# Attention and mixture-of-experts rows on one core: all heads normalised by ScalarE, half-tile transposes behind the attention products, new row orders

## What was changed

ScalarE normalises all four heads, and VectorE's own `norm_probs` goes. The normalised tokens and the router weights are transposed as 64-row halves into two banks each, and the copies out of PSUM gather the halves. The banks are dealt out anew, and each engine's order within a row is another; TensorE's order as a whole is shown below, without its waits.

```diff
-        SC_BANK = (B[2], B[7], B[1], B[6])
-        PT_BANKS = (psum[:, 3:5], psum[:, 3:5])
-        Q_BANK = B[5]
+        SC_BANK = (B[7], B[6], B[0], B[3])
+        PT_BANKS = (psum[:, 4:6], psum[:, 1:3])
+        Q_BANK = B[7]
...
-        TT_BANK = B[4]
-        WT_BANK = B[7]
+        TT_BANKS = psum[:, 4:6]
+        WT_BANKS = psum[:, 0:2]
...
+        def halves(ap):
+
+            return ap.rearrange("p (t k j) -> p k t j", k=2, j=HALF)
+
+        def halves_of(pair):
+
+            return pair[:, :, 0:T * HALF].rearrange("p k (t j) -> p k t j", j=HALF)
...
-        PE_LAG, ACT_LAG, DVE_LAG, POOL_LAG, SP_LAG = 5, 4, 5, 6, 7
+        PE_LAG, ACT_LAG, DVE_LAG, POOL_LAG, SP_LAG = 4, 4, 5, 5, 7
...
-                    for t in range(T):
-                        mm = transpose(TT_BANK[:, t * P:(t + 1) * P], tn[:, (off - k) % 2, t])
+                    for t in range(T):
+                        for half in range(2):
+                            part = slice(half * HALF, (half + 1) * HALF)
+                            mm = nc.tensor.transpose(TT_BANKS[:, half, t * HALF:(t + 1) * HALF],
+                                                     tn[part, (off - k) % 2, t], ident[part, part])
...
-                    transpose(WT_BANK[:, 0:P], w3[:]).then_inc(wT_ready, 1)
+                    for half in range(2):
+                        part = slice(half * HALF, (half + 1) * HALF)
+                        mm = nc.tensor.transpose(WT_BANKS[:, half, 0:HALF], w3[part], ident[part, part])
+                    mm.then_inc(wT_ready, 1)
...
-                    nc.scalar.copy(tt[0][:, (off - k) % 2], TT_BANK[:, 0:L]).then_inc(tthi_s, 1)
+                    nc.scalar.copy(halves(tt[0][:, (off - k) % 2]), halves_of(TT_BANKS)).then_inc(tthi_s, 1)
...
-                def norm_probs(h, k):
-                    till(dve, rsum_s[h], n[k])
-                    for a in range(T):
-                        last = V.tensor_scalar(prob[:, (off - k) % 2, h, a], prob[:, (off - k) % 2, h, a],
-                                               rsum[:, (off - k) % 2, h, a:a + 1], None, ALU.mult)
-                    last.then_inc(prob_s[h], 1)
```

More of the change, by code:

```diff
@@ L74, in metaformer_kernel @@
         B = [psum[:, k] for k in range(8)]
-        SC_BANK = (B[2], B[7], B[1], B[6])
-        PT_BANKS = (psum[:, 3:5], psum[:, 3:5])
-        Q_BANK = B[5]
+        SC_BANK = (B[7], B[6], B[0], B[3])
+        PT_BANKS = (psum[:, 4:6], psum[:, 1:3])
+        Q_BANK = B[7]
         K_BANK = B[6]
[L80 to L83, removed]
-        TT_BANK = B[4]
-        WT_BANK = B[7]
[L86 to L89, removed]
+        U_BANK = B[2]
+        V_BANK = B[6]
+        AT_BANK = B[2]
+        WO_BANK = B[5]
+        TT_BANKS = psum[:, 4:6]
+        WT_BANKS = psum[:, 0:2]
+        WB_BANK = B[0]
+        EC_BANK = (B[1], B[4])
+        EA_BANK = (B[3], B[6])
+        EB_BANK = (B[0], B[7])
         ident = sb("ident", [P, P])
@@ L315, in group_tile @@
             return (xg[:, (off - lag) % 4, row, t], ln1[:, par, row, 0, t:t + 1], ln1[:, par, row, 1, t:t + 1])
-        FIRST_LOGITS = 0
-        FIRST_EXPERTS = 4
+        FIRST_LOGITS = 1
+        FIRST_EXPERTS = 3
         FIRST_OUTPUT = 3
-        PE_LAG, ACT_LAG, DVE_LAG, POOL_LAG, SP_LAG = 5, 4, 5, 6, 7
+        PE_LAG, ACT_LAG, DVE_LAG, POOL_LAG, SP_LAG = 4, 4, 5, 5, 7
         def drive2(eng, step, lag, peeled=0):
@@ L582, in tokens_transposed @@
                 def tokens_transposed(k):
-                    till(pe, tn_s, n[k])
+                    till_alone(pe, tn_s, n[k])
                     for t in range(T):
-                        mm = transpose(TT_BANK[:, t * P:(t + 1) * P], tn[:, (off - k) % 2, t])
+                        for half in range(2):
+                            part = slice(half * HALF, (half + 1) * HALF)
+                            mm = nc.tensor.transpose(TT_BANKS[:, half, t * HALF:(t + 1) * HALF],
+                                                     tn[part, (off - k) % 2, t], ident[part, part])
                     mm.then_inc(tt_ready, 1)
@@ L596, in weights_transposed @@
                     till(pe, w3hi_s, n[k])
-                    till(pe, w3lo_s, n[k])
-                    transpose(WT_BANK[:, 0:P], w3[:]).then_inc(wT_ready, 1)
+                    till_alone(pe, w3lo_s, n[k])
+                    for half in range(2):
+                        part = slice(half * HALF, (half + 1) * HALF)
+                        mm = nc.tensor.transpose(WT_BANKS[:, half, 0:HALF], w3[part], ident[part, part])
+                    mm.then_inc(wT_ready, 1)
                 def weighted_biases(k):
@@ L611, in step2 @@
                 if on[3]:
[L612 to L625, removed]
@@ L626, in step2 @@
-                if on[1]:
[L627 to L651, removed]
@@ L652, in step2 @@
-                if on[1]:
-                    turn(1, (gated_s, n[3]), (v_s_s, n[2]), (thu_s, n[1] - 1))
+                    turn(1, (ttlo_s, n[3] - 1), (pT_s[0], n[2] - 1), (pT_s[2], n[2] - 1), (x1_s, n[3] - 1))
+                    bias_row(3)
+                if on[4]:
+                    turn(1, (wT_s, n[4] - 1), (pT_s[1], n[2] - 1), (pT_s[3], n[2] - 1), (yc_s[0], n[4] - 1))
+                    experts(EC_BANK[0], 0, 2 * EXC, 2 * D + E, ec_ready[0], 4)
+                if on[0]:
+                    turn(1, (ya_s[1], n[4] - 1), (lgt_s[2], n[0] - 1), (lgt_s[3], n[0] - 1), (v_s_s, n[1] - 1),
+                         (klo_s, n[0] - 1))
+                    project_keys(0)
+                    turn(1, (yb_s[1], n[4] - 1), (lgt_s[0], n[0] - 1), (lgt_s[1], n[0] - 1), (qlo_s, n[0] - 1))
+                    project_queries(0)
@@ L654, in step2 @@
+                if on[1]:
+                    turn(1, (gated_s, n[2] - 1), (pT_s[1], n[2] - 1), (pT_s[3], n[2] - 1), (thu_s, n[1] - 1))
                     project_gates(1)
                 if on[3]:
-                    turn(2, (lgt_s[4], n[1]), (lgt_s[5], n[1]), (x1_s, n[3] - 1))
-                    bias_row(3)
+                    output(3)
                 if on[4]:
-                    turn(2, (lgt_s[0], n[1]), (lgt_s[1], n[1]), (yc_s[0], n[4] - 1))
-                    experts(EC_BANK[0], 0, 2 * EXC, 2 * D + E, ec_ready[0], 4)
@@ L661, in step2 @@
[L661 to L666, removed]
-                if on[0]:
[L668 to L671, removed]
@@ L672, in step2 @@
-                if on[3]:
[L673 to L679, removed]
+                    turn(2, (lgt_s[6], n[0] - 1), (lgt_s[7], n[0] - 1), (ya_s[0], n[4] - 1))
@@ new lines, in step2 @@
+                    experts(EA_BANK[0], 0, 0, EXC * D, ea_ready[0], 4)
+                if on[1]:
+                    turn(1, (klo_s, n[0]), (ya_s[1], n[4] - 1), (lgt_s[2], n[0] - 1), (lgt_s[3], n[0] - 1),
+                         (v_s_s, n[1] - 1))
+                    project_values(1)
+                if on[4]:
+                    turn(1, (x1w_s, n[4] - 1), (wT_s, n[4] - 1), (lgt_s[4], n[0] - 1), (lgt_s[5], n[0] - 1),
+                         (yb_s[0], n[4] - 1))
+                    experts(EB_BANK[0], 0, EXC, EXC * D, eb_ready[0], 4)
@@ new lines, in step2 @@
+                if on[2]:
+                    turn(1, (yc_s[0], n[4]), (wT_s, n[4] - 1), (pT_s[1], n[2] - 1), (pT_s[3], n[2] - 1))
+                    turn(1, (thu_s, n[1]), (gated_s, n[2] - 1), (pT_s[1], n[2] - 1), (pT_s[3], n[2] - 1))
+                    probs_transposed(1, 2)
+                    probs_transposed(3, 2)
+                    turn(1, (yc_s[1], n[3] - 1), (ttlo_s, n[3] - 1), (pT_s[0], n[2] - 1), (pT_s[2], n[2] - 1))
+                    turn(1, (x1_s, n[3]), (ttlo_s, n[3] - 1), (pT_s[0], n[2] - 1), (pT_s[2], n[2] - 1))
+                    probs_transposed(2, 2)
+                    probs_transposed(0, 2)
@@ new lines, in step2 @@
+                if on[0]:
+                    turn(1, (v_s_s, n[1]), (klo_s, n[0]), (ya_s[1], n[4] - 1), (lgt_s[2], n[0] - 1),
+                         (lgt_s[3], n[0] - 1))
+                    turn(1, (qlo_s, n[0]), (yb_s[1], n[4] - 1), (lgt_s[0], n[0] - 1), (lgt_s[1], n[0] - 1))
+                    scores(0, 0)
+                    turn(1, (yb_s[0], n[4]), (x1w_s, n[4] - 1), (wT_s, n[4] - 1), (lgt_s[4], n[0] - 1),
+                         (lgt_s[5], n[0] - 1))
+                    turn(1, (ya_s[0], n[4]), (lgt_s[6], n[0] - 1), (lgt_s[7], n[0] - 1))
+                    scores(1, 0)
@@ new lines, in step2 @@
+                if on[2]:
+                    turn(2, (pT_s[1], n[2]), (pT_s[3], n[2]), (thu_s, n[1]), (gated_s, n[2] - 1))
+                    attend(0, 2)
+                    attend(1, 2)
+                if on[3]:
+                    turn(2, (pT_s[0], n[2]), (pT_s[2], n[2]), (yc_s[1], n[3] - 1), (ttlo_s, n[3] - 1))
+                    turn(2, (pT_s[0], n[2]), (pT_s[2], n[2]), (x1_s, n[3]), (ttlo_s, n[3] - 1))
+                    tokens_transposed(3)
+                if on[4]:
```

(152 more changed lines are left out.)

## The program it belongs to

```python
x = layernorm(_ln_c(x), gamma, beta)
q, k, v = x @ Wq * C ** -0.5, x @ Wk, x @ Wv           # 4 heads of 64
dpa = einsum('nsqhc,nsvhc->nsqvh', k, q) + bias + pair_bias
attention = softmax(dpa, axis=3)
out = einsum('nsqvh,nsvhc->nsqhc', attention, v) * sigmoid(x @ Wu + bu)
x1 = x_in + (out @ Wo + bo) * mask
t = _ln_t(x1)
top_p, top_i = top_k(softmax(t @ router_w + router_b), 2)   # normalised to sum 1
y = x1 + sum_k top_p[k] * (t @ expert_w[top_i[k]] + expert_b[top_i[k]])
```

## Where the time went without the edit

| what | before |
|---|---|
| time, median of 3 | 3450.66 us (3448.91 to 3451.07) |
| profiled execution: time / span | 3449.63 us / 3447.8 us |
| TensorE busy | 3320.6 us (96%) |
| VectorE busy | 3199.9 us (93%) |
| ScalarE busy | 3053.6 us (89%) |
| GpSimd busy | 2702.9 us (78%) |
| mean granted TensorE clock | 0.993 of full speed |

### Its profile

The page is one execution under the profiler, slowest core; times in us unless marked ns, Lnnn a source line. Parts: engine busy times, 40 slices in busy tenths (PEclk is TensorE's granted clock), DMA queues, the critical chain, the costliest instruction groups (busy, mean ns, idle before and its releaser), DMA issues. The chain is left out here.

```text
span 3447.8 us, 127198 instructions
## 1 busy us (share of the span) xinstructions
PE 3320.6 (96%) x33284; PEld 2874.2 (83%) x33284; DVE 3199.9 (93%) x13508; ACT 3053.6 (89%) x9089; POOL 2702.9 (78%) x5348
## 2 busy tenths in 40 slices
PE   6778999999999999999999999999999999999996
PEld 2337888888888888888888888888888888888885
DVE  8877999999999999999999999999999999999996
ACT  7878999999999999999999999999999999999994
POOL 7754888888888888888888888888888888888886
PEclk9999999999999999999999999999999999999998
DMA  9970111110111110111001111011110011101110
GB/s 294 303 241 22 33 32 32 32 32 32 32 32 32 32 32 32 32 32 32 32 32 32 32 32 32 32 32 32 32 32 32 32 32 32 32 32 32 32 33 15
DMA packets 166945, 171.95 MB, mean 50 GB/s; under 512 B 16708, under 2 KB 149752, under 8 KB 166776
## 3 DMA queue, kind: packets, MB, share of 16 engines
q1 hardware_dynamic: 166904, 171.48, 15.7%
HBM read 103.26 MB, written 68.16 MB: 50 GB/s over the span
## 5 line engine op out<-in xcount | busy, mean ns | idle before, releaser
L740 ACT ACTIVATE prob<-prob,neg_max 128x256 f32<-128x256 f32 x2048 | 1061.4, 522 | 15.0 <-DVE neg_max L961 14.8
L961 DVE CUSTOM_DVE_ANT_0 prob<-bank,neg_bias 128x256 f32<-128x256 f32 x2048 | 745.0, 420 | 63.7 <-PE bank L534 63.5
L1048 DVE TENSOR_TENSOR Y<-bank,wt 128x384 f32<-128x384 f32 (+1 forms) x1536 | 730.0, 503 | 9.8 <-issue 4.4
L1216 POOL TENSOR_TENSOR Y<-Y 128x512 f32<-128x512 f32 x512 | 661.5, 1292 | 59.7 <-issue 48.1
L748 ACT ACTIVATE prob<-prob,rsum 128x256 f32<-128x256 f32 x1536 | 674.3, 512 | 0.0
L757 ACT COPY pT<-bank 128x512 f32<-128x512 f32 x1024 | 550.7, 595 | 77.8 <-PE bank L549 75.9
L478 PE MATMUL bank<-we_hi,tt_hi 128*128 128x384 f32 (+1 forms) x1536 | 569.9, 371 | 0.1
L563 PE MATMUL bank<-pT,v_s 128*64 128x256 f32 x4096 | 500.9, 387 | 3.2 <-ACT pT L757 3.2
L478 PE MATMUL bank<-we_lo,tt_hi 128*128 128x384 f32 (+1 forms) x1536 | 494.4, 322 | 0.0
L478 PE MATMUL bank<-we_hi,tt_lo 128*128 128x384 f32 (+1 forms) x1536 | 492.2, 320 | 0.0
L740 ACT ACTIVATION_READ_ACCUMULATOR prob<-prob,neg_max 128x1 f32 x2048 | 421.8, 206 | 1.0 <-issue 1.0
(11 more groups left out here) (127 smaller groups left out, 9796.0 us busy)
## 6 DMA issues: line engine op xcount, KB each, us to landing
xg<-in_x_dram SPq DMA_DIRECT2D x32, 1024.0 KB, 8.3
xres<-in_x_dram SPq DMA_DIRECT2D x256, 128.0 KB, 2.1
inputs_t<-xt SPq DMA_DIRECT2D x128, 256.0 KB, 6.3
xt_f<-inputs_t SPq DMA_DIRECT2D x256, 128.0 KB, 2.1
out_dram<-outb SPq DMA_DIRECT2D x256, 128.0 KB, 1.9
pair_bias<-pb SPq DMA_DIRECT2D x128, 8.0 KB
neg_bias<-pair_bias SPq DMA_DIRECT2D x1, 896.0 KB, 5.7
stage_e<-in_L_ffn_expert_w_dram SPq DMA_DIRECT2D x1, 512.0 KB, 7.1
```

The costliest lines, as they stand in the source:

```text
L740: nc.scalar.activation(prob[:, (off - k) % 2, h, a], prob[:, (off - k) % 2, h, a], ACT.Exp, scale=-1.0, bias=neg_max[:, (off - k) % 2, h, ...
L961: V.tensor_tensor_reduce(prob[:, (off - k) % 2, h, a], SC_BANK[h][:, a * L:(a + 1) * L], neg_bias[:, h, a], 1.0, 0.0, ALU.add, ALU.min, ne ...
L1048: V.tensor_tensor(Y[:, (off - k) % 2, t, first * D:(first + num) * D] .rearrange("p (e c) -> p e c", e=num), bank[:, 0:num * D].rearrange( ...
L1216: Q.tensor_tensor(Y[:, (off - k) % 2, t, 0:4 * D], Y[:, (off - k) % 2, t, 0:4 * D], Y[:, (off - k) % 2, t, 4 * D:8 * D], ALU.add).then_inc ...
```

## A guess before measuring

The order of TensorE's work was taken to bound the 12.30 us row; 0.2 to 0.3 us saved gave about 12.05, plus 0.05 for waits 12.10, 0.20 less, times 256 is 51 us: 3400 us expected, range 3345 to 3475.

## Timing with the edit

The edit saved 0.87% of the run time.

| what | before | after |
|---|---|---|
| time, median of 4 | 3449.8 us | 3419.6 us (3416.5 to 3423.9) |
| ratio to before | | 0.9913 [0.9896, 0.9931] |
| profiled execution: time / span | 3449.63 / 3447.8 us | 3423.89 / 3422.0 us |
| TensorE busy | 3320.6 us | 3285.2 us |
| VectorE busy | 3199.9 us | 2901.5 us |

The kernel is 30 us faster, against 51 us forecast; the time lies inside the stated range.

A forecast was written before the change was run, and what follows sets the result against it.

The forecast's parts named there:

- One entry and one exit fewer: Joining TensorE's two probability-transpose runs ahead of the scores spares one half-tile entry and exit, 0.2 to 0.3 us a row.
- ScalarE at 12.07 us a row: ScalarE takes over the fourth head: 11.19 us a row plus 0.88 us makes 12.07, a little less by overlap.
- 0.05 us for waits of two full engines on each other: TensorE and ScalarE, equally full near 12.05 us, cannot hide waits for each other; 0.05 us allowed, giving 12.10 us.
- The strongest way to a slower kernel: Half of ScalarE's 1.1 us idle stays as waits for TensorE: row 12.6 us, kernel about 3530 us (slower: 0.22).

## Looking back

### Why the prediction was right in its direction and half right in its size

The main cause of the measured gain is that TensorE's probability transposes, 64 rows high between products of full height, stand in one run instead of two. TensorE's time in them and in the products ahead of them fell by 0.50 us a row; 0.07 us of that comes back in the expert products, which leaves 0.43. With that run cut in two once more, and nothing else changed, a row took 12.99 us instead of 12.21 and the kernel 3619.6 us instead of 3419.6; 0.54 us of the 0.78 lay at the seams, the rest was a later start of what hangs on them.

Such a seam has two parts. One is the change of tile shape. Where no wait held TensorE, the first transposes came 0.09 to 0.10 us late; at the other end, 16 transposes ahead of an expert product took 0.64 us, against 0.51 inside the joined run, and the product behind them handed on 0.11 us late: about a third of a microsecond for an entry and an exit. The Trainium skill's page "TensorEngine Tiling (Array Packing)", section "Key Properties", says that changing the tiling mode drains TensorE; the trace agrees in that TensorE lost time at these changes, with the prices above, which the page does not give. The other part is a wait for a bank. Before, the second run was held by ScalarE's copy of the first, out of the banks that both used, in all 33 rows between 2000 and 2400 us: the values took 0.21 us more than now, of which 0.12 was this wait, by estimate. That wait went with the joined run and the separate banks together. In the run that was cut again, VectorE's reading of an expert product held the transposes, some 0.2 of the 0.54 us. No run changed the banks alone, so the split of the 0.43 us, 0.31 for the shape and 0.12 for the wait, stays an estimate.

- *One entry and one exit fewer, 0.2 to 0.3 us a row.* Right in mechanism, and near in size with some luck. The forecast read 0.2 us behind the values as the entry, which by that estimate was for the larger part the wait for ScalarE's copy, and 0.11 us for the exit, which cost 0.24 with the transposes ahead of it.
- *ScalarE at 12.07 us a row, a little less by overlap.* Right: 11.92 us, and 0.88 us for a head.
- *0.05 us for waits of two full engines on each other.* This term failed. Of the 0.50 us, 0.46 came back: 0.31 in the token and router transposes, 0.15 in scores and attention, and only 0.04 us net was saved elsewhere. At least 0.33 of the 0.46 is waits: the 0.15, for ScalarE's copies of the probabilities and for GpSimd's tokens, and 0.18 in the transposes. The row ended at 12.21 us, not 12.10.

What stands in place of that term is a ring of three engines, with one that was only 80% busy among them. GpSimd waits for ScalarE's router gate, works 6.2 us up to the normalised tokens, TensorE transposes them 0.25 us later, ScalarE copies them, and has 5.0 us of unbroken work before the next gate: 12.17 us together, a row. The forecast had looked for the limit in the busiest engines alone, and had taken the half-tile transposes to cost nothing.

Four runs show that the ring was in the changed kernel's row, not TensorE's own work alone. With one exponential of ScalarE moved ahead of the token copy the kernel took 3398.8 us. With the token and router transposes as full tiles TensorE had less to do (0.48 against 0.56 us up to the experts), and yet the kernel took 3435.4 us: the token copy came 0.1 us later. With ScalarE lightened by 0.6 us a row (head 2 normalised in one column alone) it took 3399.5 us, and with the router gate 0.5 us earlier besides, 3372.7 us. The first and the last two won less than had been expected of the ring (3340 to 3375, 3305 to 3345 and 3310 to 3350 us): in all of them GpSimd's tokens still held TensorE's sequencer (the part that issues its instructions) in every row between 2000 and 2400 us, so what TensorE would take without that wait is not shown.

So the 0.31 us has two parts. Where GpSimd was earliest, in the last of these runs, the half-tile transposes behind attention take about 0.38 us against 0.25 before: 0.13 us is the most that they cost by themselves. The other 0.18 us is the wait for GpSimd's tokens, and what follows from it: the router transposes, whose data had been ready for nearly 4 us, start 0.6 us after the tokens are there. The sequencer's records show why. Behind the wait for the tokens stand one more waiting instruction ahead of the token transposes and three more ahead of the router transposes, all for signals long given; they follow each other 0.11 to 0.15 us apart, and the router transposes start 0.06 us after the last. The Trainium skill's page "TensorE: Matmul & The Clock Gate", section "Architectural detail: the array is 16× 32×32, not 1× 128×128", says that TensorE's queue can pull weight loads ahead of running products. The trace agrees where loads overlap the products (in 400 us of the changed kernel, loads are under way for 355.9 us and products for 397.1); behind the wait, the lead is gone.

*The strongest way to a slower kernel: half of ScalarE's 1.1 us of idle time stays.* 0.29 us of it stayed, all of it the wait for the token transposes. The move of the fourth head was not the risk that the forecast saw in it: with head 2 back on VectorE, behind its token remainders, the kernel took 3495.7 us, since the expert weighing came late.

Three things are open: what separate banks alone would have brought; what the half tiles behind attention cost when GpSimd is wholly in time; and why GpSimd is late every fourth row, which costs 0.3 us in that row. The loop's body is four rows long, and its branch falls on VectorE there ahead of the token statistics that GpSimd waits for; this was not tested.

### What to carry to other kernels

Group TensorE's work by tile shape: an entry into half tiles cost 0.09 us here and an exit 0.24, and one more run of half tiles, with the bank wait that it brought, 0.54 us a row. Before a gap between two shapes is put down to the shape, look whether a wait for a bank stands in it. Once several engines are over 90% busy, don't read the limit from the busiest of them; follow the waits from one engine to the next until the chain closes, add its terms, and see whether the sum is the length of the step. Then an early start of a small instruction that others wait for is a cheap gain: here it brought as much as 0.6 us less work a row on the fullest engine (23 us against 24, by the ratios to the kernel before).

### What the runs showed of the hardware

- Full-tile transposes of the tokens delivered later than half tiles: the copy started 0.45 to 0.48 us after their start, against 0.37 to 0.38 with four half tiles, although TensorE was through with them sooner.
- A pair of VectorE scalings of 128x256 took 1.10 us at one place of the row; in the kernel before, 65 of them took 879 ns each in the mean, with 0.35 us for the shortest and 1.40 for the longest. What stretched them there was not tested.
- A hand-over from engine to engine showed as 0.14 us from the end of ScalarE's gate to GpSimd's use of it, and as 0.25 us from GpSimd's last token tile to TensorE's transposes; behind the latter the next transposes came 0.35 us later in the mean, where the same four take 0.17 to 0.20 us when GpSimd's signal came before the last attention product had started.
- TensorE's waiting instructions for signals long given followed each other 0.11 to 0.15 us apart behind a wait that had held; a wait that had held showed its record 0.03 us after the signal, in 292 cases of the kernel before.
